# Table lookup: one VectorE instruction per term, and the sum on GpSimd

### What does this kernel compute?

```python
def _ghost_linear(x, idx, lut):          # lut has 16 float32 values
    w = lut[idx]
    return jnp.einsum('bsh,oh->bso', x, w)
gate = _ghost_linear(x, gate_idx, lut)   # idx: 1376 x 512
up = _ghost_linear(x, up_idx, lut)       # idx: 1376 x 512
h = jax.nn.silu(gate) * up
return _ghost_linear(h, down_idx, lut)   # idx: 512 x 1376
```

### Which lines change?

VectorE now makes a whole term, (index equals k) times table entry k, in one two-operation instruction with a float32 result, in one of two buffers: the first half of the result tile, which held the raw indices, and a buffer in the place of the two bf16 masks. The first term goes straight to the accumulator. GpSimd adds the other 15 terms to the accumulator, one per listed step, behind its own normalization of that step. VectorE waits before term k (from 3 on) until the sum holds term k-2. The list of steps for `gqa` is another; that for `mha` is as it was. The first element of a job's list is at step 6 instead of 7.

```diff
--- before.py
+++ after.py
@@ -582,13 +582,15 @@
         W = idx_d.shape[2]
         self.lut = c.sb("lut", [P, self.NLUT])
         self.idb = c.sb("idb", [P, W], BF16)
-        self.eq = c.sb("eq", [P, 2, W], BF16)
+        self.eq = c.sb("eq", [P, W])
         self.w = c.sb("lut_w", [P, 2, W], F32R)
         self.idx, self.acc = self.w[:, 0, :].bitcast(I32), self.w[:, 1, :].bitcast(F32)
+        self.term = [self.w[:, 0, :].bitcast(F32), self.eq[:, :]]
         self.s_lut, self.s_idx, self.s_idb, self.s_eq, self.s_acc = (
             c.sem("lut"), c.sem("idx"), c.sem("idb"), c.sem("eq"), c.sem("acc"))
         self.s_hi, self.s_lo, self.s_out, self.s_tick = c.sem("lut_hi"), c.sem("lut_lo"), c.sem("lut_out"), c.sem("lut_tick")
-        self.n = 0
+        self.s_ptick = c.sem("lut_ptick")
+        self.n = self.m = 0
 
     def sp_start(self, sp):
         sp.dma_start(self.lut[:, :], self.lut_d[None, :].to_broadcast([P, self.NLUT])).then_inc(self.s_lut, 16)
@@ -610,12 +612,6 @@
     def act_hi(self, act, job):
         act.wait_ge(self.s_acc, at(job, self.NLUT, self.NLUT))
         act.activation(self.w[:, 0, :], self.acc, ACT.Copy).then_inc(self.s_hi, 1)
-
-    def dve_compare(self, dve, job, k):
-        if k >= 2:
-
-            dve.wait_ge(self.s_acc, at(job, self.NLUT, k - 1))
-        dve.tensor_scalar(self.eq[:, k % 2, :], self.idb[:, :], float(k), None, ALU.is_equal).then_inc(self.s_eq, 1)
 
     def dve_terms(self, dve, job, count):
 
@@ -623,18 +619,22 @@
             k = self.n
             if k == 0:
                 dve.wait_ge(self.s_idb, at(job, 1, 1))
-                self.dve_compare(dve, job, 0)
-            if k + 1 < self.NLUT:
-                self.dve_compare(dve, job, k + 1)
-            dve.wait_ge(self.s_eq, at(job, self.NLUT, k + 1))
-            e = self.eq[:, k % 2, :]
-            if k == 0:
-                dve.tensor_scalar(self.acc, e, self.lut[:, 0:1], None, ALU.mult).then_inc(self.s_acc, 1)
-            else:
-                dve.wait_ge(self.s_acc, at(job, self.NLUT, k))
-                dve.scalar_tensor_tensor(out=self.acc, in0=e, scalar=self.lut[:, k:k + 1], in1=self.acc,
-                                         op0=ALU.mult, op1=ALU.add).then_inc(self.s_acc, 1)
+            if k >= 3:
+
+                dve.wait_ge(self.s_acc, at(job, self.NLUT, k - 1))
+            dve.tensor_scalar(self.acc if k == 0 else self.term[k % 2], self.idb[:, :], float(k), self.lut[:, k:k + 1],
+                              ALU.is_equal, ALU.mult).then_inc(self.s_acc if k == 0 else self.s_eq, 1)
             self.n += 1
+
+    def pool_terms(self, pool, job, count):
+
+        for _ in range(count):
+            k = self.m
+            if k >= 1:
+                hold(pool, self.s_eq, at(job, self.NLUT - 1, k), self.s_ptick)
+                pool.wait_ge(self.s_acc, at(job, self.NLUT, k))
+                pool.tensor_tensor(self.acc, self.acc, self.term[k % 2], ALU.add).then_inc(self.s_acc, 1)
+            self.m = (k + 1) % self.NLUT
 
     def dve_lo(self, dve, job):
         assert self.n == self.NLUT
@@ -894,7 +894,7 @@
     GATE_AT = (20, 24, 28, STEPS)
     VAR_AT, POW_AT, RSTD_AT, XN_AT = 3, 3, 5, 6
     SHIFT_AT, SPLIT_AT = (12, 14, 16, 18), (13, 15, 17, 19)
-    TERMS_AT = (7, 9, 11, 13, 15, 17, 18, 18, 19, 22, 22, 23, 26, 26, 27, 27)
+    TERMS_AT = (6, 7, 8, 10, 11, 12, 14, 16, 17, 18, 20, 21, 22, 24, 25, 26)
     CONVERT_AT, HI_AT, LO_AT = 5, 29, 30
     QKV_AT, WO_AT = 18, 1
     LAST = ITS - B
@@ -985,6 +985,7 @@
                         norm.pool(pool, it - 2 - LAST)
                     if 0 <= it < ITS:
                         fl.pool_norm(pool, it * STEPS + s)
+                        lk.pool_terms(pool, it, TERMS_AT.count(s))
 
         @block.scalar
         def _(act):
@@ -1333,6 +1334,9 @@
                         norm.pool(pool, it - 1)
                     if it < NB:
                         fl.pool_norm(pool, it * STEPS + s)
+                        piece, z = divmod(s, LUT_STEPS)
+                        if z in TERMS_AT:
+                            lk.pool_terms(pool, it * PIECES + piece, 1)
 
         @block.scalar
         def _(act):
```

### Where does the old version spend its time?

How to read it: one execution, slowest core, us unless ns; L and a number is a source line. 1 busy time by engine, 2 the same in 40 slices (tenths; PEclk the granted TensorE clock), 3 DMA queues, 4 the chain that set the end, 5 groups by cost and what they waited for, 6 DMA issues and landing times. The chain is left out here.

```text
span 2765.5 us, 43540 instructions
## 1 busy us (share of the span) xinstructions
PE 2500.5 (90%) x14016; PEld 1595.8 (58%) x14016; DVE 1780.0 (64%) x4225; ACT 1222.4 (44%) x3453; POOL 832.0 (30%) x1251
## 2 busy tenths in 40 slices
PE   5589999999999999997189999999999998599997
PEld 3265666666666666654055555555555554488886
DVE  3458777878787878886346778778687776121221
ACT  1235444444444444453145666666665654111111
POOL 0044444444343444431013434343333332000000
PEclk8799999999999999999589999999999988799998
DMA  8612222222122222222400121322212201721110
GB/s 304 195 65 85 77 92 77 100 77 89 70 91 70 89 77 77 77 85 96 160 31 13 70 92 51 115 87 76 93 43 78 85 32 67 311 83 39 66 65 35
DMA packets 103073, 248.11 MB, mean 90 GB/s; under 512 B 19800, under 2 KB 23896, under 8 KB 98048
## 3 DMA queue, kind: packets, MB, share of 16 engines
q1 hardware_dynamic: 102768, 245.22, 24.6%
q10 hardware_dynamic: 80, 0.08, 0.0%
HBM read 164.99 MB, written 84.49 MB: 90 GB/s over the span
## 5 line engine op out<-in xcount | busy, mean ns | idle before, releaser
L340 POOL TENSOR_SCALAR mha_w<-mha_w,mha_rs 128x128 f32<-128x128 f32 (+3 forms) x512 | 348.8, 693 | 622.7 <-DVE mha_rs L295 622.4
L340 POOL TENSOR_SCALAR gqa_w<-gqa_w,gqa_rs 128x128 f32<-128x128 f32 (+3 forms) x512 | 329.1, 649 | 674.2 <-DVE gqa_rs L295 673.6
L327 ACT ACTIVATE gqa_w<-bank,gqa_nmax 128x128 f32<-128x128 f32 (+3 forms) x512 | 270.3, 528 | 526.8 <-DVE gqa_nmax L282 526.1
L327 ACT ACTIVATE mha_w<-bank,mha_nmax 128x128 f32<-128x128 f32 (+3 forms) x512 | 270.4, 528 | 311.7 <-DVE mha_nmax L282 303.4
L282 DVE TENSOR_REDUCE mha_nmax<-bank 128x1 f32<-128x128 f32 (+3 forms) x512 | 246.5, 482 | 223.8 <-PE bank L234 222.5
L282 DVE TENSOR_REDUCE gqa_nmax<-bank 128x1 f32<-128x128 f32 (+3 forms) x512 | 245.9, 482 | 192.2 <-PE bank L234 191.2
L1490 PE MATMUL bank<-mha_h,mha_wqkv 128*128 128x512 f32 x768 | 236.0, 424 | 63.7 <-DVE mha_wqkv L1625 63.7
L815 PE MATMUL bank<-mlp_h,mlp_w 128*128 128x512 f32 (+1 forms) x1056 | 248.8, 392 | 23.9 <-DMA mlp_w<-w_work 22.8
L246 PE MATMUL bank<-all_ident,mha_w 128*128 128x128 f32 x1280 | 241.3, 291 | 6.7 <-ACT mha_pt L310 2.9
L230 PE MATMUL bank<-mha_kt,mha_qt 32*128 32x256 f32 (+3 forms) x1024 | 238.6, 496 | 2.8 <-ACT mha_w L327 2.4
L815 PEld LDWEIGHTS bank<-mlp_h,mlp_w 128*128 128x128 f32 (+1 forms) x1056 | 197.2, 187 | 69.2 <-issue 24.7
(11 more groups left out here) (182 smaller groups left out, 4060.5 us busy)
## 6 DMA issues: line engine op xcount, KB each, us to landing
gqa_h<-h_work SPq DMA_DIRECT2D x16, 2048.0 KB, 7.9
mlp_w<-w_work SPq DMA_DIRECT2D x11, 1536.0 KB, 22.2
gqa_x<-x_work SPq DMA_DIRECT2D x16, 1024.0 KB, 5.3
x_work<-gqa_x SPq DMA_DIRECT2D x16, 1024.0 KB, 4.6
mha_h<-h_work SPq DMA_DIRECT2D x8, 2048.0 KB, 7.9
h_work<-mha_ln_hh SPq DMA_DIRECT2D x32, 512.0 KB, 3.1
mlp_h<-h_work SPq DMA_DIRECT2D x5, 2048.0 KB, 10.4
w_work<-gqa_lut_w SPq DMA_DIRECT2D x16, 528.0 KB, 3.1
```

The source lines that it names most:

```text
L327: act.activation(self.w[:, u % self.WR, 0:n * P], self.scores(u)[:, 0:n * P], ACT.Exp, bias=self.nmax[:, k:k + 1], accum_out=self.sums[:, ...
L340: pool.tensor_scalar(w, w, self.rs[:, k:k + 1], 1.0, ALU.mult, ALU.mult).then_inc(self.s_norm, 1)
```

### What were the times without the change?

| | |
|---|---|
| time, median of 3 | 2758.29 us (2754.85 to 2764.93) |
| the profiled execution: time / span | 2767.22 / 2765.5 us |
| TensorE busy | 2500.5 us (90%), granted clock 0.949 |
| VectorE busy | 1780.0 us (64%) |
| ScalarE busy | 1222.4 us (44%) |
| GpSimd busy | 832.0 us (30%) |
| DMA | 248.11 MB, mean 90 GB/s |

### What was predicted before the run?

TensorE was taken to bound both attention stages. Key-add waits of 15 to 45 us and 0 to 10 us in the second stage, with up to 10 us back, summed to about +30 us: 2788 us, range 2748 to 2855.

### What happened to the run time?

Slower: a run takes 2.9% more time than it did.

The changed kernel takes 2840.19 us (median of four runs, 2836.27 to 2844.6) against 2759.81 us before: the ratio is 1.0292, 95% interval 1.0266 to 1.0317. It is 80 us slower. Slower was forecast, but 2788 us, within 2748 to 2855 us: the time lies inside the range, and the loss is nearly three times the 28 us that were forecast.

A forecast was written before the change was run, and what follows sets the result against it.

The forecast's parts named there:

- The sign: Whole kernel: slower, chance 0.55, against 0.20 for faster and 0.25 for within 0.5%.
- TensorE bounds both stages; what can be given back is its 26 us of idle time: Attention stages, 200 to 1250 us: TensorE busy 1024.2 of 1050 us, so only its 26 us idle there can be regained.
- VectorE's waits for the sum, four places per job, about 2 us each, are covered by its saved time: VectorE's new term waits for an add whose norm it just released, four times per job, about 2 us each, at no cost.
- the saved time: VectorE's lookup: 20.7 us per job falls to 7.7 us, 13 us less per job and some 400 us in all.
- A term costs 0.48 us: VectorE's sixteen new instructions per job: each about as long as the earlier float32 product, 0.48 us, 7.7 us per job.
- 1 to 3 us of new TensorE wait in each of 15 rounds for the last key add, 15 to 45 us: First stage: GpSimd's last key add comes about 3.6 instead of 2.2 us after release, so TensorE's key transposes wait.
- The second stage: 0 to 10 us, with up to 10 back: Second attention stage, without rotary adds: 0 to 10 us lost, up to 10 us regained from VectorE's relief.
- GpSimd's adds take 1.38 us: GpSimd's 15 float32 adds per job: about 1.38 us each, 21 us per job, 660 us in all.

### Why the prediction missed the size

The sign was right: GpSimd, in order and in the path of the normalized rows, got too much to do. The forecast loss was about 30 us, the measured one 80 us.

**The main cause.** The change ties VectorE's list to GpSimd's with only two term buffers, and it puts a table add ahead of the last key add of a round (GpSimd's rotary add on the keys, which TensorE then transposes). Each costs time on a path to TensorE. In the changed kernel VectorE waits 245.8 us for buffers that GpSimd's sum still holds. With a third buffer in both attention stages these waits fell to 14.2 us and the kernel from 2840.2 to 2802.8 us. With the seventh table add also moved behind the last key add, TensorE's wait for that add fell from 24.8 to 3.1 us and the kernel to 2773.8 us. These two explain 66 of 83 us (the kernel before took 2757.2 us beside these runs), or 56 to 61 us where only the 19 to 23 us of the first stage are counted for the key add. Moving the split of the looked-up weights later gave 5 us more; 12 us remain unexplained.

Part of the loss stands in the granted clock. TensorE was at 1.2 instead of 2.4 GHz for 168 us of its busy time, against 129 us before the change. The second stage's matmul of 512 columns with the values took 1060 ns on average at the low level and 604 ns at the high one, so the 40 us more are worth an estimated 17 us. With both repairs, 121 us of busy time were at the low level. No run holds the clock fixed, so the gain of each repair has its share of this in it.

**"TensorE bounds both stages; what can be given back is its 26 us of idle time": wrong, and the step that failed rests on it.** The busy share of 97.5% in the first stage was read as work. With GpSimd's adds cut to 16 of 528 columns, which leaves out most of the table sum and leaves VectorE with less busy time than before the change (1546.1 instead of 1780.0 us), the kernel took 2684.1 us. The first stage was 42 us shorter than before the change, where TensorE had been idle for 30 us, and TensorE's busy time for the same 14016 matmuls was 2455.0 instead of 2500.5 us. With the adds moved onto VectorE, VectorE's busy time rose by 117 us and the kernel by 72 us. GpSimd's normalizations got shorter too in the first of these two runs (909 to 801 ns at 512 columns in the first stage), but in the second, where GpSimd has as much to do as before the change, they did not (928 ns). So VectorE's list was already on the path before the change. The idle time in the profile was no bound on what could be gained, and the high busy share no protection against a longer list of VectorE.

The Trainium skill, Perfetto Trace Analysis, section "Identifying the Most-Contended Engine", says that the busy share of TensorE's matmuls is a poor measure of how near a kernel is to its limit, because they are pipelined. This case agrees in that the same matmuls were "busy" 2455.0 and 2533.2 us in two runs; of these 78 us an estimated 24 are the clock's (112 and 168 us of busy time at 1.2 GHz, by the same two durations).

**"VectorE's waits for the sum, four places per job, about 2 us each, are covered by its saved time": this is the step that failed.** The forecast put the waits at nothing. Their total was foreseen well: 4 x 32 waits of 2 us are 256 us, and there were 211 of 1.2 us on average, 245.8 us in all, the longest 2.1 us. An add stands behind a normalization that VectorE releases with a reciprocal in the same step or the one before. But the saved time was to be 400 us and was 139 us in VectorE's busy total. 139 saved and 246 waited makes its list 107 us longer, not shorter, and taking the waits away with a third buffer gave 37 of the 80 us back. The scale fits: with the adds on VectorE itself, its list was 117 us longer by plain work, and the kernel took 2830 us.

**"A term costs 0.48 us": wrong, it took 0.66 to 0.84 us,** 721 ns on average, which is 122 us more over the 512 terms. The 482 ns came from 14 products of the first stage, all at one place of a round. In the second stage the same product had taken 681 ns, and the masks took 387 ns on average in the first stage where single ones took 280 to 300 ns: that the same work varies by place was there to be read. Two more parts of the missing saving stand beside this one. The lookup had cost 19.4 us per job over both stages and not the first stage's 20.7, and VectorE's other instructions took 63 us more in sum, such as the add into x, 1053 instead of 762 ns. The shortest new term took 466 ns, the longest 1544 ns.

The Trainium skill, SBUF — State Buffer, section "Who interferes with whom", says that a VectorE instruction of the tensor-scalar kind may take the pair of ports to SBUF, the on-chip buffer, that it shares with GpSimd and then excludes it for a whole instruction, while one with two inputs in SBUF collides only with GpSimd instructions that read SBUF. The runs fit both: constant fills on GpSimd in place of the adds brought the two-input add into x back from 1053 to 777 ns, and the terms went from 655–839 to 816–888 ns.

**"1 to 3 us of new TensorE wait in each of 15 rounds for the last key add, 15 to 45 us": right.** The trace shows 15 waits, 22.4 us, in the first stage, and taking the cause away shortened that stage by 19 to 23 us (1129.1 to 1110.6 and 1105.8 us in two runs).

**"The second stage: 0 to 10 us, with up to 10 back": wrong, it lost 46.0 us (904.0 to 950.0 us).** This is where the step that failed shows: the forecast for the first stage, about 30 us, nearly met its 28 us. No rotary adds stand in the second stage, but the buffers do: VectorE waited 140 us in it, and a third buffer in that stage alone took 27 of the 46 us away. The prediction had looked for conflicts of the two lists in the first stage only. That the first stage came out near is in part luck, since its 106 us of waits for the sum were put at nothing too: a third buffer there made it 15 us shorter.

**"GpSimd's adds take 1.38 us": right,** 1.39 to 1.41 us.

What stays open: with the third buffers, the seventh table add behind the last key add and the later split, VectorE's list is shorter than before the change (1642 us busy and 17 us of waits, against 1780 us), and the kernel is still 12 us slower. With GpSimd's adds cut to 16 columns a shorter list of VectorE went with 75 us less than before the change, so something takes that back. What it is, isn't shown. GpSimd's 600 us more are a candidate: its adds behind only the second normalization of each pair that one reciprocal releases gained nothing (926.4 against 922.9 us in the second stage). The longer terms are another, since the fills lengthened them too; no run separates them from GpSimd's time. The single stages also vary by up to 14 us between runs whose program for them is the same, so parts under 10 us are not attributed, and the 15 us of the third buffer in the first stage are near that limit.

### To carry to other kernels

When work is split between two in-order engines, count for each hand-over which step's result the receiving list needs and when the other list gets to it: with a ring of two buffers and a partner that runs about two steps behind, VectorE waited 246 us here though it was busy 58% and GpSimd 50% of the time, and a third buffer was worth 37 us. On an engine that also feeds the critical path, put the added work behind the instruction with the least slack; one add moved by one step gave some 20 us. And don't take a high busy share of TensorE as proof that it bounds: first ask what a shorter list on the next engine would change, by an experiment that leaves its work out.

### What did the hardware show unexpectedly?

- An instruction of VectorE with one input, bf16 to float32 over 528 columns, took from 466 to 1544 ns in the changed kernel. Beside constant fills of 512 columns (549 to 563 ns on average each) it was longer on average than beside float32 adds of 1.4 us (847 and 721 ns), and with no table adds on GpSimd it took 558 ns.
- A fused multiply-and-add of a bf16 mask (821 to 923 ns) with its mask (333 to 387 ns) was cheaper on VectorE than a ready float32 term (520 to 598 ns) and a plain float32 add (807 to 988 ns), by 117 us of busy time over the kernel.
- TensorE's recorded busy time for one and the same list of matmuls ranged from 2455.0 to 2533.2 us, of which 112 and 168 us were at 1.2 GHz.
